# Attention probabilities turned by VectorE and a DRAM scratch instead of TensorE, attention product two steps on

**Profile.** The page is one execution under the profiler, slowest core; times in us unless marked ns, Lnnn a source line. Parts: engine busy times, 40 slices in busy tenths (PEclk is TensorE's granted clock), DMA queues, the critical chain, the costliest instruction groups (busy, mean ns, idle before and its releaser), DMA issues. The chain is left out here.

```text
span 817.7 us, 12326 instructions
## 1 busy us (share of the span) xinstructions
PE 778.1 (95%) x4006; PEld 656.2 (80%) x4006; DVE 497.2 (61%) x1078; ACT 409.5 (50%) x1563; POOL 367.5 (45%) x331
## 2 busy tenths in 40 slices
PE   6999999999999999999999999999999789499997
PEld 5788787888888888888888888888887668378885
DVE  6675431555656556565565666565567659994636
ACT  4465234565565656656565565656555533122221
POOL 5443425353644544635635536446234569900101
PEclk9999999999999999999999999999999989799999
DMA  9532001100100101001001011010010312200101
GB/s 304 178 128 78 14 14 52 40 26 27 53 27 26 50 4 53 26 27 51 27 26 53 13 41 53 1 52 27 1 52 1 117 52 87 80 1 1 52 0 52
DMA packets 23455, 40.19 MB, mean 49 GB/s; under 512 B 3040, under 2 KB 5216, under 8 KB 23392
## 3 DMA queue, kind: packets, MB, share of 16 engines
q1 hardware_dynamic: 23392, 39.41, 15.0%
HBM read 37.30 MB, written 2.10 MB: 48 GB/s over the span
## 5 line engine op out<-in xcount | busy, mean ns | idle before, releaser
L729 ACT ACTIVATE sx<-sx,neg_max 128x128 f32<-128x128 f32 x256 | 99.7, 390 | 164.2 <-DVE neg_max L970 164.2
L461 POOL TENSOR_TENSOR q_rstd<-q_ms,neghalf 128x4 f32<-128x4 f32 x64 | 64.6, 1009 | 229.0 <-DVE q_ms L956 228.9
L974 DVE RECIPROCAL rsum<-esum 128x4 f32<-128x4 f32 x64 | 11.4, 178 | 107.7 <-ACT sx L729 107.7
L986 DVE TENSOR_TENSOR x<-x,bank 128x512 f32<-128x512 f32 x64 | 44.0, 687 | 50.5 <-PE bank L1342 50.5
L1310 PEld LDWEIGHTS bank<-k_t,q_t 128*128 128x128 f32 x512 | 67.8, 193 | 7.2 <-ACT q_t L613 2.2
L1291 PE MATMUL bank<-wq_hi_a,x_hi 128*128 128x512 f32 x176 | 72.4, 412 | 0.0
L1340 PE MATMUL bank<-wo_hi_a,at_hi 128*128 128x512 f32 x176 | 72.4, 412 | 0.0
L965 DVE SCALAR_TENSOR_TENSOR sx<-bank,q_rstd,mask_sb 128x128 f32<-128x128 f32 x256 | 71.5, 342 | 0.0
L461 POOL TENSOR_TENSOR rstd<-ve,neghalf 128x1 f32<-128x1 f32 (+1 forms) x18 | 11.8, 654 | 132.5 <-DVE ve L925 126.8
L1310 PE MATMUL bank<-k_t,q_t 128*128 128x128 f32 x512 | 68.6, 278 | 1.9 <-ACT q_t L613 1.9
L1293 PE MATMUL bank<-wq_hi_a,x_lo 128*128 128x512 f32 x176 | 69.3, 394 | 0.0
(11 more groups left out here) (182 smaller groups left out, 2166.4 us busy)
## 6 DMA issues: line engine op xcount, KB each, us to landing
raw<-wq_t SPq DMA_DIRECT2D x32, 256.0 KB, 2.9
raw<-wo_t SPq DMA_DIRECT2D x32, 256.0 KB, 2.8
raw<-w SPq DMA_DIRECT2D x24, 256.0 KB, 2.7
cols<-x_cols SPq DMA_DIRECT2D x8, 256.0 KB, 3.0
ctx_raw<-ctx_t SPq DMA_DIRECT2D x8, 256.0 KB, 4.4
wk_raw<-wkv_t SPq DMA_DIRECT2D x8, 256.0 KB, 5.3
rows<-x_rows SPq DMA_DIRECT2D x8, 256.0 KB, 2.8
x<-x_nat SPq DMA_DIRECT2D x2, 1024.0 KB, 9.0
```

The costliest lines, as they stand in the source:

```text
L461: return pool.tensor_tensor(dst, src, neghalf[:, 0:n], ALU.pow)
L729: ins = act.activation(sx[:, h, :], sx[:, h, :], ACT.Exp, bias=neg_max[:, h:h + 1], accum_out=esum[:, h:h + 1])
```

**Old kernel.**

- median of 3 runs: 819.28 us (818.27 to 819.97)
- the profiled execution's own time: 819.46 us
- its span in the profile: 817.7 us
- TensorE (PE) busy: 778.1 us, 95%
- weight loads (PEld) busy: 656.2 us, 80%
- VectorE (DVE) busy: 497.2 us, 61%
- ScalarE (ACT) busy: 409.5 us, 50%
- GpSimd (POOL) busy: 367.5 us, 45%
- moved by DMA: 40.19 MB in 23455 packets

**Computes.**

```python
x = layernorm(x + self_attention(x))
# cross attention: 32 heads in 8 groups of 4, head size 128, one key/value head per group
q = rmsnorm(x @ wq.T, q_w)                     # (8, 32, 128, 128)
k = rmsnorm(repeat(ctx @ wk.T, 4), k_w)
v = repeat(ctx @ wv.T, 4)
attn = softmax(q @ k.T / sqrt(128) + mask)     # per batch and head 128 x 128
x = layernorm(x + (attn @ v) @ wo.T)
x = layernorm(x + mixture_of_three_experts(x)) # two layers each, top 2 per batch
```

**Change tried.** The transposes of the probabilities on TensorE go. VectorE normalises in place (`sx`), then turns `sx` in 32x32 blocks into `p_b`. SyncE writes `p_b` (256 KB) to one of two DRAM scratch areas and reads it back in four transfers, with the blocks regrouped, into one of two `pt` buffers; the high and low parts are now taken from `pt` in SBUF instead of from the PSUM bank. Rows of the turned matrix come out ordered (block, head, row), which the access patterns of the attention's high and low parts undo. The product of step i is made in step i+2 (before: i+1), right behind the scores. Loads of weights are spread over the steps among the new transfers, and the order behind the loop is changed to match.

```diff
+            def p_out(t):
+                n = t % 2
+                sp.wait_ge(s.p_blocked, t + 1)
+                after(sp, s.p_in_dma[n], 16 * NB * (t // 2))
+                sp.dma_start(p_dram[n], p_b[:]).then_inc(s.p_out_dma[n], 16)
+
+            def p_in(t):
+                n = t % 2
+                sp.wait_ge(s.p_out_dma[n], 16 * (t // 2 + 1))
+                after(sp, s.p_lo_done, t - 1)
+                blocks = p_dram[n].rearrange("(i c) (j f) -> j c i f", i=NB, j=NB)
+                for j in range(NB):
+                    sp.dma_start(pt[NR * j:NR * j + NR, n].rearrange("p (i f) -> p i f", i=NB),
+                                 blocks[j]).then_inc(s.p_in_dma[n], 16)
...
+            for i in range(NT):
+                g, j = i // B, i % B
+                p_out(i)
+                p_in(i)
+                if j == 0 and g < G - 1:
+                    load_wq(4 * g + 6)
...
             def save_p(t):
-                act.wait_ge(s.p_turned, t + 1)
+                act.wait_ge(s.p_in_dma[t % 2], 16 * NB * (t // 2 + 1))
                 after(act, s.pv_done, t)
-                copy(pt_hi[:], pb[1][:]).then_inc(s.p_hi_done, 1)
+                copy(pt_hi[:], pt[:, t % 2, :]).then_inc(s.p_hi_done, 1)
...
                 exps(i)
-                if i >= 1:
-                    save_p(i - 1)
                 if i + 1 < NT:
                     save_q(i + 1)
+                if 1 <= i < LAST:
+                    save_p(i - 1)
...
-                after(dve, s.p_turned, t)
-                dve.tensor_tensor(pr[:], sx[:], rsum[:].unsqueeze(2).to_broadcast([P, R, P]), ALU.mult).then_inc(s.p_done, 1)
+                dve.tensor_tensor(sx[:], sx[:], rsum[:].unsqueeze(2).to_broadcast([P, R, P]), ALU.mult).then_inc(s.p_normed, 1)
+
+            def block_probs(t):
+                dve.wait_ge(s.p_normed, t + 1)
+                after(dve, s.p_out_dma[(t - 1) % 2], 16 * ((t + 1) // 2))
+                dve.transpose(out=p_b[:].rearrange("p (j h r) -> p h j r", j=NB, h=R),
+                              in_=sx[:].rearrange("p h (j c) -> p h j c", j=NB)).then_inc(s.p_blocked, 1)
...
+                scores(i)
                 if i >= 2:
                     attention_rest(i - 2)
-                scores(i)
                 if b >= 1:
                     ln_apply(2 + b, b - 1)
                 normalise(i)
-                if i >= 1:
+                block_probs(i)
+                if 1 <= i < LAST:
                     p_rest(i - 1)
...
-            def turn_p(t):
-                pe.wait_ge(s.p_done, t + 1)
-                after(pe, s.p_lo_done, t)
-                for h in range(R):
-                    ins = pe.transpose(pb[1][:, bass.ts(h, P)], pr[:, h, :], ident[:])
-                ins.then_inc(s.p_turned, 1)
...
             for i in range(NT):
                 scores(i)
+                if i >= 2:
+                    attend(i - 2)
                 if i + 2 < NT:
                     queries(i + 2)
                 if i >= NT - 4:
                     turn_x2(i - NT + 4)
-                if i >= 1:
-                    turn_p(i - 1)
                 if i + 1 < NT:
                     turn_q(i + 1)
                 if i >= 2:
                     project_out(i - 2)
-                if i >= 1:
-                    attend(i - 1)
...
-            turn_p(LAST)
             turn_x2(4)
             before_activation(0, 0)
+            attend(LAST - 1)
+            before_activation(0, 1)
+            project_out(LAST - 1)
+            turn_x2(5)
             attend(LAST)
-            project_out(LAST - 1)
+            before_activation(0, 2)
             project_out(LAST)
-            turn_x2(5)
-            before_activation(0, 1)
             turn_x2(6)
-            before_activation(0, 2)
+            before_activation(0, 3)
             turn_x2(7)
-            before_activation(0, 3)
```

More of the change, by code:

```diff
@@ L42 @@
 RING = 6
+NR = 32
+NB = P // NR
 SELF_SCALE = float(P) ** -0.5
@@ L113, in __init__ @@
         self.s_rsum = sem("s_rsum")
-        self.p_done = sem("p_done")
-        self.p_turned = sem("p_turned")
+        self.p_normed = sem("p_normed")
+        self.p_blocked = sem("p_blocked")
         self.p_hi_done = sem("p_hi_done")
@@ L152, in __init__ @@
         self.x_dma = [sem(f"x_dma{i}") for i in range(2)]
+        self.p_out_dma = [sem(f"p_out_dma{i}") for i in range(2)]
+        self.p_in_dma = [sem(f"p_in_dma{i}") for i in range(2)]
 def after(eng, sem, value):
@@ L161, in build @@
 def build(nc, x_nat, x_cols, x_rows, ctx_t, mask, wq_t, wkv_t, wo_t, qn_w, kn_w,
-          gate_wt, gate_last, gate_bias, w1, b1_t, w2, b2, out):
+          gate_wt, gate_last, gate_bias, w1, b1_t, w2, b2, out, p_dram):
     with ExitStack() as stack:
@@ L255, in build @@
         sx = sb("sx", [P, R, P])
-        pr = sb("pr", [P, R, P])
-        pt_hi = sb("pt_hi", [P, R, P], F32R)
-        pt_lo = sb("pt_lo", [P, R, P], F32R)
+        p_b = sb("p_b", [P, R * P])
+        pt_hi = sb("pt_hi", [P, R * P], F32R)
+        pt_lo = sb("pt_lo", [P, R * P], F32R)
         at_hi = sb("at_hi", [P, R, P], F32R)
         at_lo = sb("at_lo", [P, R, P], F32R)
+        pt = sb("pt", [P, 2, R * P])
         assert cur[0] <= at_k_only
@@ L423, in load_ff @@
                     sp.dma_start(raw[:, n % 4, :], (w1, w2)[w][e, k * P:(k + 1) * P, :]).then_inc(s.ff_dma[n % 4], 16)
-            load_ff(0, 4)
+            load_wq(4)
+            load_wq(5)
+            for i in range(NT):
[4 more added lines that the diff above has]
+                    load_wq(4 * g + 6)
+                if j == 1 and g < G - 1:
+                    load_wo(4 * g + 4)
+                if j == 2 and g < G - 1:
+                    load_wq(4 * g + 7)
+                if j == 3 and g < G - 1:
+                    load_wo(4 * g + 5)
+                if j == 4 and g < G - 1:
+                    load_wo(4 * g + 6)
+                if j == 5 and g < G - 2:
+                    load_wq(4 * g + 8)
+                if j == 6 and g < G - 2:
+                    load_wq(4 * g + 9)
+                if j == 7 and g < G - 1:
+                    load_wo(4 * g + 7)
+                if i == NT - 6:
+                    sp.wait_ge(s.wq_lo_done, 4 * G)
+                    sp.wait_ge(s.wo_lo_done, 4 * G)
+                    load_ff(0, 4)
+                if i == NT - 2:
+                    load_ff(4, 6)
             sp.wait_ge(s.s_done, NT)
@@ L428, in _ @@
                 sp.dma_start(gate_b[:, e, :], gate_wt[e:e + 1, :].to_broadcast([P, D])).then_inc(s.gate_dma, 16)
-            load_ff(4, 24)
+            load_ff(6, 24)
             sp.wait_ge(s.at_lo_done, LAST + 1)
@@ L740, in save_attention @@
                 after(act, s.o_done, t)
-                copy(at_hi[:], pb[PV_BANK][:]).then_inc(s.at_hi_done, 1)
+                copy(at_hi[:].rearrange("p h (i r) -> p i h r", i=NB),
+                     pb[PV_BANK][:].rearrange("p (i h r) -> p i h r", i=NB, h=R)).then_inc(s.at_hi_done, 1)
             def row_sum(b):
@@ L775, in _ @@
                     row_sum(i - NT + 4)
-            save_attention(LAST - 1)
-            save_p(LAST)
             save_x2(4)
             row_sum(4)
+            save_p(LAST - 1)
             def activate(unit, m):
@@ L791, in activate @@
                 copy(hid_hi[:, m, :], hid[:, m % 2, :]).then_inc(s.hid_hi_done, 1)
+            act.wait_ge(s.p_blocked, NT)
             activate(0, 0)
-            save_attention(LAST)
[L795 to L798, removed]
+            save_attention(LAST - 1)
+            save_p(LAST)
+            activate(0, 1)
+            save_x2(5)
+            row_sum(5)
+            save_attention(LAST)
+            activate(0, 2)
+            save_x2(6)
+            row_sum(6)
+            activate(0, 3)
+            save_x2(7)
+            row_sum(7)
             for t in range(4):
@@ L961, in scores @@
                 dve.wait_ge(s.s_done, t + 1)
-                after(dve, s.p_done, t)
+                after(dve, s.p_blocked, t)
                 dve.wait_ge(s.q_rsqrt, t + 1)
@@ L975, in normalise @@
                 dve.wait_ge(s.s_rsum, t + 1)
-                after(dve, s.p_turned, t)
-                dve.tensor_tensor(pr[:], sx[:], rsum[:].unsqueeze(2).to_broadcast([P, R, P]), ALU.mult).then_inc(s.p_done, 1)
+                dve.tensor_tensor(sx[:], sx[:], rsum[:].unsqueeze(2).to_broadcast([P, R, P]), ALU.mult).then_inc(s.p_normed, 1)
[4 more added lines that the diff above has]
+                              in_=sx[:].rearrange("p h (j c) -> p h j c", j=NB)).then_inc(s.p_blocked, 1)
             def p_rest(t):
                 dve.wait_ge(s.p_hi_done, t + 1)
-                rest(pt_lo[:], pb[1][:].rearrange("p (h t) -> p h t", h=R), pt_hi[:]).then_inc(s.p_lo_done, 1)
+                rest(pt_lo[:], pt[:, t % 2, :], pt_hi[:]).then_inc(s.p_lo_done, 1)
             def add_o(t):
@@ L989, in attention_rest @@
                 dve.wait_ge(s.at_hi_done, t + 1)
```

(26 more changed lines are left out.)

**Effect.** Change in run time: -3.1%.

| | before | changed |
|---|---|---|
| median | 818.77 us (4 runs, 817.21 to 819.97) | 792.97 us (4 runs, 791.88 to 796.59) |
| ratio | | 0.9693, 95% interval 0.9663 to 0.9723 |
| span of the profile | 817.7 us | 794.9 us |
| PE busy | 778.1 us | 752.6 us |
| DVE busy | 497.2 us | 557.6 us |

The changed kernel is 25.8 us faster by the medians, 22.8 us by the two profiles: its profiled execution took 796.59 us, the slowest of its four. On a second chip the ratio was 0.9718 (0.970 to 0.9737).

What follows compares the result with a forecast made beforehand. TensorE was taken to bound the loop. From 819.3 us, 25 us came off for the transposes, 4 were added for the last six steps and 1 for late steps: 799, leaned to 798 us, range 790 to 813 us.

Steps and rivals of the forecast that it cites:

- TensorE bounds the loop, 0.43 us a step over 58 steps, 25 us: In the loop: the turned probabilities hold TensorE 0.43 us a step, all on the path; removing them gives 25 us.
- The microsecond reckoned for late steps: In the loop: 1 us counted as lost because VectorE would finish some steps late.
- VectorE takes up the turning, 6.5 to 7.3 us of a 7.5 us step: In the loop: VectorE, with block turning and waits for exponentials, fills 6.5 to 7.3 us of 7.5, some steps late.
- my 0.77: On VectorE: block turning of 128x512 in SBUF estimated at 0.77 us, from the normalisation of the same shape.
- The round trip takes 6 to 7 us and holds, narrowly: Through DRAM, blocks' end to product two steps on: 6 to 7 us, against 9 us less 1.3 us for two parts.
- my 2.8: In the round trip: the transfer out to DRAM estimated at 2.8 us.
- Four us lost in the last six steps, where VectorE has layer norms too: Last six steps: VectorE carries layer norms too, turning adds up to 0.8 us each, some 4 us back.
- Behind the loop losses and gains even out: Behind the loop: the last product's longer delay costs a few us, earlier loading of expert weights returns about as much.

**Why the prediction was right.**

The forecast was 798 us in a range of 790 to 813; 793.0 was measured. The main cause: TensorE is busy for 100% of the loop, and each step lost its four transposes. A step went from 7.92 to 7.51 us, and 57 of them (7.93 us in the mean before) give 23.6 us; the two profiles differ by 22.8 us in all, since what was gained and lost outside the loop nearly cancels. With four transposes that nothing depends on put back into each step, the step was 7.95 us and the kernel 818.8 us, its old time.

**TensorE bounds the loop, 0.43 us a step over 58 steps, 25 us.** Right. Measured 0.41 us. The microsecond reckoned for late steps was not needed: all 57 took 7.51 us. The difference of the starts carried this, not the duration of 0.60 us that the timeline shows for the transposes: the matmuls are pipelined, and 58 x 0.60 would have given 35 us.

**VectorE takes up the turning, 6.5 to 7.3 us of a 7.5 us step.** Right. The block turning took 0.71 us against my 0.77, and VectorE is busy 45.20 / 8 = 5.7 us a step. Its waits for the exponentials, 70.7 / 64 = 1.1 us, come on top: 6.8 us of 7.51.

**The round trip takes 6 to 7 us and holds, narrowly.** Right, narrow margin included. From the end of the block turning to the landing of the last piece it took 5.3 to 6.3 us in most steps; in one step the turning ended at 407.2 us, the last piece landed at 413.7 and the high part was begun at 413.8. The transfer out landed in 2.0 us at the median (3.0 in that step) against my 2.8; the four back are issued one behind the other over 1.74 us, and at the median each lands 2.0 us after its issue. In the loop the low part was ready 0.1 to 1.4 us ahead of the product that reads it. With VectorE turning straight into the read buffer, without the scratch, the step was the same 7.51 us, so the trip costs the loop nothing. The Trainium skill, "VectorE: DVE Perf Modes", section "The three transpose paths", says that VectorE turns 32x32 blocks only, and warns that a plain DMA copy that transposes by strides is many times slower than the DMA's own transpose. The first is why the scratch is there. The second doesn't apply here, since the blocks are already turned and the read back moves pieces of 512 bytes; no run here transposes by DMA.

**Why two steps on.** The prediction named the arrival two steps later only as room for the round trip. The runs showed more. With the product one step on and all else as changed, the step was 7.95 us and the kernel 820.1 us: TensorE waited for the low part in each step and VectorE for the scores, so that VectorE's delays beside GpSimd came through. With the new order and the turning left on TensorE it was 820.5 us. Either half alone gives nothing; together they give all. That holds for VectorE's order as it is; one step of distance with another order of its work was not tried.

**Four us lost in the last six steps, where VectorE has layer norms too.** This is the term that was mis-sized. The last six steps took 51.3 us before and 49.3 after, 2.0 us gained where I added 4: 6 us off, where the whole forecast was 5 us too high, since smaller terms went the other way. Only the last three are longer than the rest, in both kernels, 27.5 us before and 26.8 after. TensorE waited there for low parts from VectorE, 4.2 us before and 3.9 after, so the turning on VectorE made the waits no longer.

**Behind the loop losses and gains even out.** In sum right, but by a way I did not see, so this part of the forecast was luck. The gate starts 31.4 us after the last scores instead of 36.6, a gain of 5.2 us. With the order changed alone it was 33.7, so 2.9 us come with the order; the rest was not traced. From the gate to the end it takes 148.0 us instead of 143.0. Of these 5.0 us, 2.3 are lost up to the picking of the experts and 2.7 behind it.

The 2.7 us: from the picks to the third expert's second layer it took 14.3 us before and 17.0 now, with TensorE busy nearly throughout in both. The 12 matmuls behind the picks ran at a granted clock of 0.50, the level of 1.2 GHz, and took 5.27 us instead of 2.85. The view of busy time by stretch shows it in the changed kernel (PE clock granted: the third number from the right):

```profile
690.00:695.00 5.00, 2.94 (x10) 1.98 (x8) 4.69 (x20) 1.51 (x2) 1.96 (x2) 0.84 0.00 0
695.00:700.00 5.00, 4.74 (x12) 3.88 (x13) 4.58 (x17) 0.00 (x0) 0.00 (x0) 0.50 0.01 3
700.00:705.00 5.00, 5.00 (x20) 3.98 (x20) 4.93 (x8) 0.69 (x2) 0.00 (x0) 0.83 0.00 0
```

and in the kernel before, where the picks are done at 720.7 us:

```profile
715.00:720.00 5.00, 3.70 (x9) 2.90 (x10) 4.62 (x24) 1.50 (x2) 0.00 (x0) 0.67 0.01 3
720.00:725.00 5.00, 5.00 (x24) 3.96 (x23) 4.52 (x20) 0.00 (x0) 0.00 (x0) 0.99 0.01 2
```

Before the fall TensorE of the changed kernel was busy 2.94 of 5 us, waiting for VectorE. The kernel before has such a slow stretch too, but ahead of the picks, while VectorE's arithmetic set the time: it cost nothing there.

The 2.3 us lie in VectorE's gate instructions. GpSimd's splits of expert weights ended at 715.0 us before, 1.8 us ahead of the gate's small arithmetic; now they end at 692.0 us, 2.9 us behind its start. Beside them two groups of three small instructions take 1.74 and 1.46 us instead of 0.50 each, and a low part 1.40 instead of 0.69; the gate's first product gave 0.6 us back. The splits' end moved by 22.9 us, as the kernel's did.

That those slow instructions hold the end was not shown. With the last four splits held back until the picks, the picks came 6.6 us earlier and the time stayed the same, 796.27 beside 796.32 us. The splits then met the additions behind the picks (5.65 us for four instead of 2.74), TensorE waited 6.62 us, and its next 12 matmuls took 5.26 us instead of 2.72, at a granted clock of 0.53 instead of 1.00. The slow stretch had moved, not gone. What would bring the 5 us back stays open; it is shown only that holding back those splits does not.

**What to carry to other kernels.**

Where one engine is busy all the time in a long loop, an operation taken off it is worth the distance of the starts, step for step, and a detour of some 6 us through DRAM costs the loop nothing if a further step of distance is there to hide it. Give that distance together with the move: it is also what absorbs the uneven delays of the engine that took the work. An order that gains time ahead of a stretch in which two engines slow each other must be judged by the kernel's end, not by the start of that stretch. Where a TensorE that was kept waiting goes on at half its clock, look which of its matmuls that falls on.

**What the runs showed of the hardware.**

VectorE and GpSimd slow each other, and the mean durations on the page hide by how much. A product of the gate, two inputs in SBUF, took 1.40 us beside a split on GpSimd and 0.69 us alone; the normalisation 1.69 and 0.69 us; four additions 5.65 and 2.74 us. GpSimd's own pair of split instructions took 1.48 and 1.60 us beside the gate, 1.04 and 1.29 us in the loop. Three small instructions with one tensor input and a column of scalars took 1.46 us beside a split and 0.50 us alone. The block turning, with one input, took 711 to 715 ns in all its 64 executions, though 23 of them lay beside work of GpSimd. This fits the Trainium skill, "SBUF — State Buffer", section "SBUF: two separate sides", by which the two engines share one pair of ports, locked for a whole instruction, and a VectorE instruction takes it when it has two inputs in SBUF or runs in a two-port mode. Whether the three small instructions ran in such a mode no run here shows.

Writing 256 KB to DRAM took 2.0 us from issue to landing at the median, less than the 2.8 us of reading a weight of that size; each read of 64 KB landed in 2.0 us at the median.

In three profiles a stretch of TensorE at about half clock came behind a wait of it for VectorE: of 2.38 us in the kernel before (0.51 granted behind it, 0.43 us between the starts of its matmuls, 0.23 at full clock), of 2.32 us in the changed kernel (0.50 granted), of 6.62 us with the splits held back (0.53).
